# Relation tables of a graph layer: two node tiles at a time on the two 64-row halves of the array

## The diff under test

A pair of tiles is transposed by one transpose, so that the first tile's features lie on partitions 0 to 63 and the second's on 64 to 127. The relation weights are loaded twice, once on each half of the partitions, and the table matmul of the first tile of a pair uses the lower 64 rows, that of the second the upper 64. One root matmul serves both tiles, with a 128 by 128 block-diagonal weight. The bias leaves the matmul: it is loaded to all partitions and added by VectorE as the root product is copied to `acc`. The row of ones goes. The number of table matmuls, their order by tile, the copies out of PSUM and the stores stay.

```diff
@@ -1017,28 +1017,32 @@
 
 def relation_nodes(nc, mem, dram, tag, w_all, root_b, rectify):
     ctx = ExitStack()
+    PAIRS = UNIT // 2
     with ctx:
         sb = lambda name, shape, dt=F32: ctx.enter_context(nc.sbuf_tensor(f"{tag}_{name}", shape, dt))
-        w_sb = sb("w", [C, R * C])
-        root_sb = sb("root", [C + 1, C])
+        w_sb = sb("w", [2 * C, R * C])
+        root_sb = sb("root", [2 * C, 2 * C])
+        bias = sb("bias", [P, C])
         h = sb("h", [P, 2, UNIT * C])
-        h_turned = sb("h_turned", [C + 1, 2, UNIT * P])
+        h_turned = sb("h_turned", [2 * C, 2, PAIRS * P])
         table = sb("table", [P, 2, UNIT, R * C])
-        turn_ps = [ctx.enter_context(nc.psum_tensor(f"{tag}_turn_ps{j}", [C, UNIT * P], F32)) for j in range(2)]
+        turn_ps = [ctx.enter_context(nc.psum_tensor(f"{tag}_turn_ps{j}", [2 * C, PAIRS * P], F32)) for j in range(2)]
         root_ps = [ctx.enter_context(nc.psum_tensor(f"{tag}_root_ps{j}", [P, 512], F32)) for j in range(2)]
         table_ps = [ctx.enter_context(nc.psum_tensor(f"{tag}_table_ps{j}", [P, R * C], F32)) for j in range(UNIT)]
         sem = mem.sems
         weights, started, turned, copied = sem["load"], sem["act_done"], sem["pe_done"], sem["act_done2"]
         made, rooted, table_copied, released = sem["pe_done2"], sem["pe_done3"], sem["dve_done3"], sem["act_done4"]
-        ones_set, acc_set = sem["made"], sem["dve_done2"]
+        acc_set = sem["dve_done2"]
         source = mem.acc if rectify else mem.xs
         block = ctx.enter_context(nc.Block())
         rows = dram["relation_table"].rearrange("(n r) c -> n (r c)", r=R)
 
         @block.sync
         def _(sp):
-            load_weights(sp, mem, [(w_sb[:, :], w_all), (root_sb[:, :], root_b)])
+            load_weights(sp, mem, [(w_sb[0:C, :], w_all), (w_sb[C:2 * C, :], w_all), (root_sb[:, :], root_b[0:2 * C, :]),
+                                   (bias[:, :], root_b[2 * C:2 * C + 1, 0:C].to_broadcast([P, C]))])
             store_units(sp, mem, table_copied, released, rows, lambda s: table[:, s, :, :], per=UNIT)
 
         @block.scalar
@@ -1052,13 +1056,13 @@
                 for s in range(2):
                     act.wait_ge(*unit_done(turned, s, i))
                     act.wait_ge(*unit_done(rooted, s - 2, i))
-                    nc.scalar.activation(h_turned[0:C, s, :], turn_ps[s][:, :], ACT.Copy).then_inc(copied.sem, 1)
+                    nc.scalar.activation(h_turned[:, s, :], turn_ps[s][:, :], ACT.Copy).then_inc(copied.sem, 1)
 
         @block.vector
         def _(dve):
-            nc.vector.memset(h_turned[C:C + 1, :, :], 1.0).then_inc(ones_set.sem, 1)
             credit_units(dve, [acc_set])
             credit_units(dve, [table_copied], UNIT)
+            dve.wait_ge(weights.sem, weights.at(64))
             with dve.Fori(0, UNITS // 2) as i:
                 for s in range(2):
                     dve.wait_ge(*unit_done(released, s - 2, i))
@@ -1066,29 +1070,37 @@
                         dve.wait_ge(made.sem, made.at(2 * UNIT + UNIT * s + t + 1) + 2 * UNIT * i)
                         nc.vector.tensor_copy(table[:, s, t, :], table_ps[t][:, :]).then_inc(table_copied.sem, 1)
                     dve.wait_ge(*unit_done(rooted, s, i))
-                    nc.vector.tensor_copy(mem.acc[:, unit_columns(2 * i + s)], root_ps[s][:, 0:UNIT * C]).then_inc(acc_set.sem, 1)
+                    nc.vector.tensor_tensor(mem.acc[:, unit_columns(2 * i + s)].rearrange("p (t c) -> p t c", c=C),
+                                            root_ps[s][:, 0:UNIT * C].rearrange("p (t c) -> p t c", c=C),
+                                            bc(bias[:, :], 1, UNIT), ALU.add).then_inc(acc_set.sem, 1)
 
         @block.tensor
         def _(pe):
-            pe.wait_ge(weights.sem, weights.at(32))
-            pe.wait_ge(ones_set.sem, ones_set.at(1))
+            pe.wait_ge(weights.sem, weights.at(64))
             credit_units(pe, [turned, rooted])
             credit_units(pe, [made], UNIT)
             with pe.Fori(0, UNITS // 2) as i:
                 for s in range(2):
-                    turn_unit(nc, mem, pe, s, i, started, copied, turned, h[:, s, :], turn_ps[s])
+                    pe.wait_ge(*unit_done(started, s, i))
+                    wait_apart(pe, mem, *unit_done(copied, s - 2, i))
+                    for q in range(PAIRS):
+                        ins = nc.tensor.transpose(turn_ps[s][:, q * P:(q + 1) * P], h[:, s, q * 2 * C:(q + 1) * 2 * C], mem.ident[:, :])
+                    ins.then_inc(turned.sem, 1)
                 for s in range(2):
                     pe.wait_ge(*unit_done(copied, s, i))
                     pe.wait_ge(*unit_done(acc_set, s - 2, i))
-                    for t in range(UNIT):
-                        turned_t = h_turned[:, s, t * P:(t + 1) * P]
-
-                        pe.wait_ge(table_copied.sem, table_copied.at(2 * UNIT + UNIT * (s - 1) + t + 1) + 2 * UNIT * i)
-                        nc.tensor.matmul(table_ps[t][:, :], turned_t[0:C, :], w_sb[:, :], start=True, stop=True).then_inc(made.sem, 1)
-                        ins = nc.tensor.matmul(root_ps[s][:, t * C:(t + 1) * C], turned_t, root_sb[:, :], start=True, stop=True)
+                    for q in range(PAIRS):
+                        for half in range(2):
+                            t, lanes = 2 * q + half, slice(half * C, (half + 1) * C)
+
+                            pe.wait_ge(table_copied.sem, table_copied.at(2 * UNIT + UNIT * (s - 1) + t + 1) + 2 * UNIT * i)
+                            nc.tensor.matmul(table_ps[t][:, :], h_turned[lanes, s, q * P:(q + 1) * P], w_sb[lanes, :],
+                                             start=True, stop=True).then_inc(made.sem, 1)
+                        ins = nc.tensor.matmul(root_ps[s][:, q * P:(q + 1) * P], h_turned[:, s, q * P:(q + 1) * P],
+                                               root_sb[:, :], start=True, stop=True)
                     ins.then_inc(rooted.sem, 1)
 
-    weights.passed(32), ones_set.passed(1)
+    weights.passed(64)
     units_passed([started, turned, copied, rooted, released, acc_set])
     units_passed([made, table_copied], UNIT)
 
@@ -2167,6 +2179,13 @@
     features[:, :E] = a["edge_attr_32"].T
     zeros = np.zeros(C, np.float32)
     w1 = a["L1_gnn_W1"]
+
+    def twice(w, b):
+        both = np.zeros((2 * C + 1, 2 * C), np.float32)
+        both[0:C, 0:C], both[C:2 * C, C:2 * C] = w, w
+        both[2 * C, 0:C], both[2 * C, C:2 * C] = b, b
+        return both
+
     w_edge = np.zeros((GROUP * FE, GROUP * C), np.float32)
     for u in range(GROUP):
         w_edge[u * FE:(u + 1) * FE, u * C:(u + 1) * C] = w1[:, 2 * C:].T
@@ -2192,8 +2211,8 @@
     given = {
         "dst": edges(a["dst"], NO_NODE), "src": edges(a["src"], PAD_SRC), "typ": edges(a["edge_type_8"], 0),
         "ew": edges(a["edge_weight"], 0), "x": x, "features": features,
-        "rel_w1": a["L0_gnn_W1"].transpose(1, 0, 2).reshape(C, R * C), "rel_root1": rows(a["L0_gnn_root1"], a["L0_gnn_b1"]),
-        "rel_w2": a["L0_gnn_W2"].transpose(1, 0, 2).reshape(C, R * C), "rel_root2": rows(a["L0_gnn_root2"], a["L0_gnn_b2"]),
+        "rel_w1": a["L0_gnn_W1"].transpose(1, 0, 2).reshape(C, R * C), "rel_root1": twice(a["L0_gnn_root1"], a["L0_gnn_b1"]),
+        "rel_w2": a["L0_gnn_W2"].transpose(1, 0, 2).reshape(C, R * C), "rel_root2": twice(a["L0_gnn_root2"], a["L0_gnn_b2"]),
         "msg_w": np.concatenate([rows(w1[:, :C].T, zeros), rows(w1[:, C:2 * C].T, a["L1_gnn_b1"])], 1),
         "w_edge": w_edge, "w2_msg": rows(a["L1_gnn_W2"].T, a["L1_gnn_b2"]),
         "w_ih": rows(a["L1_gnn_w_ih"].T, a["L1_gnn_b_ih"]), "w_hh": rows(a["L1_gnn_w_hh"].T, a["L1_gnn_b_hh"]),
```

## The computation

```python
def rgcn_conv(x, src, dst, edge_type, W, root, bias):
    seg = edge_type * N + dst
    msg = x[src]
    sums = jax.ops.segment_sum(msg, seg, num_segments=R * N)
    cnt = jax.ops.segment_sum(jnp.ones((src.shape[0],), x.dtype), seg, num_segments=R * N)
    mean = (sums / jnp.maximum(cnt, 1)[:, None]).reshape(R, N, C)
    agg = jnp.einsum('rnc,rcd->nd', mean, W)
    return agg + x @ root + bias
x = rgcn_conv(node_emb, src, dst, edge_type, W1, root1, b1)
x = jax.nn.relu(x)
x = rgcn_conv(x, src, dst, edge_type, W2, root2, b2)
```

## The kernel as it stood

| what | value |
|---|---|
| device time, median of 3 | 18911.53 us |
| span of the profiled execution | 18867.9 us |
| TensorE matmul busy | 11675.8 us (62%) |
| VectorE busy | 8363.6 us (44%) |
| GpSimd busy | 11953.7 us (63%) |
| queue q1 hardware_dynamic (all stores by the sync engine among it) | 110.69 MB, 2.2% of 16 engines' span |
| issues of relation_table<-rel_table | 52 of 1024.0 KB |

### One profiled run, no edit

One profiled execution on the slowest core, in us unless ns is written; L12 is line 12 of the kernel. 1 busy time (PEld: TensorE's weight loads), 2 busy tenths in 40 slices (PEclk: granted clock), 3 DMA queues, 4 the chain that ended last, 5 costly groups with the idle time before them and its releaser, 6 DMA issues. The chain is left out here.

```text
span 18867.9 us, 262406 instructions
## 1 busy us (share of the span) xinstructions
PE 11675.8 (62%) x52581; PEld 10269.5 (54%) x52582; DVE 8363.6 (44%) x36945; ACT 3081.3 (16%) x8612; POOL 11953.7 (63%) x12452
## 2 busy tenths in 40 slices
PE   3788888633336888874444453333533337989996
PEld 2378887333335777763444333333433335888886
DVE  5444443333333333315666523333233333777877
ACT  0023332000001222220000000000100002555553
POOL 1067776377775777716777657777477772666664
PEclk9999999999998877855555555555555555555555
DMA  0111112111113222211111211112111111111113
GB/s 18 47 34 26 26 26 32 60 26 26 26 26 32 39 39 39 39 8 31 26 26 26 24 25 26 26 26 25 23 26 26 26 26 23 32 32 32 33 32 29
DMA packets 597083, 553.53 MB, mean 29 GB/s; under 512 B 310495, under 2 KB 370824, under 8 KB 596872
## 3 DMA queue, kind: packets, MB, share of 16 engines
q0 software_dynamic: 398224, 441.00, 14.9%
q1 hardware_dynamic: 198650, 110.69, 2.2%
HBM read 474.25 MB, written 76.52 MB: 29 GB/s over the span
## 5 line engine op out<-in xcount | busy, mean ns | idle before, releaser
L482 POOL DMA_INDIRECT gin_rows<-node_table,gin_index_now x5280 | 5013.7, 950 | 2464.3 <-issue 1603.3
L607 PE MATMUL gin_ps<-gin_rows,gin_onehot 128*128 128x64 f32 x10560 | 2599.6, 428 | 3957.4 <-DMA gin_rows<-node_table,gin_index_now 3957.4
L482 POOL DMA_INDIRECT rel_rows<-relation_table,rel_index_now x3524 | 3336.3, 947 | 2248.7 <-ACT rel_index_now L502 1193.8
L607 PEld LDWEIGHTS gin_ps<-gin_rows,gin_onehot 128*128 128x128 f32 x10560 | 2351.3, 328 | 4222.6 <-DMA gin_rows<-node_table,gin_index_now 4222.6
L533 DVE TENSOR_TENSOR acc<-acc,gin_ps 128x64 f32 x5280 | 1136.3, 215 | 3839.1 <-PE gin_ps L607 3838.2
L1543 POOL DMA_INDIRECT sheaf_rows<-sheaf_table,sheaf_index_now x1792 | 1857.4, 1037 | 1229.0 <-ACT sheaf_index_now L1648 680.6
L482 POOL DMA_INDIRECT msgp_rows<-message_table,msgp_index_now x1764 | 1666.8, 945 | 705.2 <-issue 518.7
L533 DVE TENSOR_TENSOR acc<-acc,rel_ps 128x64 f32 x3520 | 767.9, 218 | 2551.5 <-PE rel_ps L607 1483.6
L544 DVE TENSOR_SCALAR gin_onehot<-iota,gin_drel_now,gin_weight_now 128x128 f32<-128x128 f32 x5280 | 1848.2, 361 | 0.2 <-issue 0.2
L607 PE MATMUL rel_ps<-rel_rows,rel_onehot 128*128 128x64 f32 x3520 | 865.0, 427 | 1375.1 <-DMA rel_rows<-relation_table,rel_index_now 1375.1
L607 PEld LDWEIGHTS rel_ps<-rel_rows,rel_onehot 128*128 128x128 f32 x3520 | 783.9, 328 | 1456.2 <-DMA rel_rows<-relation_table,rel_index_now 1271.8
(11 more groups left out here) (329 smaller groups left out, 20666.8 us busy)
## 6 DMA issues: line engine op xcount, KB each, us to landing
gin_rows<-node_table,gin_index_now POOLq DMA_INDIRECT x5280
rel_rows<-relation_table,rel_index_now POOLq DMA_INDIRECT x3524
relation_table<-rel_table SPq DMA_DIRECT2D x52, 1024.0 KB
sheaf_rows<-sheaf_table,sheaf_index_now POOLq DMA_INDIRECT x1808
msgp_features<-in_features SPq DMA_DIRECT2D x1764, 16.0 KB
msgp_rows<-message_table,msgp_index_now POOLq DMA_INDIRECT x1764
node_table<-mlp_staged SPq DMA_DIRECT2D x52, 128.0 KB
sheaf_table<-shf_staged SPq DMA_DIRECT2D x26, 192.0 KB
```

The source lines that it names most:

```text
L482: nc.gpsimd.indirect_dma_start(out=rows[:, slot * width:(slot + 1) * width], out_offset=None, in_=table, in_offset=bass.IndirectOffsetOnAx ...
L607: ins = nc.tensor.matmul(ps[j % RING][:, u * C:(u + 1) * C], onehot[:, slot, :], rows[:, slot * C:(slot + 1) * C], start=True, stop=True)
```

## Forecast, written ahead of the run

The prediction took TensorE to bound both table stages: a turn falls from 22.67 to 15.6 us, 26 turns save 184 us, and longer weight loads return about 3, giving 18732 us, 8 times in 10 between 18650 and 18823.

## Measured

New time over old: 0.9823, so faster.

| | device time, median | executions |
|---|---|---|
| before | 18910.97 us | 4 (18896.34 to 18920.58) |
| after | 18572.46 us | 4 (18570.47 to 18574.65) |

The ratio is 0.9823, with a 95% interval of 0.9809 to 0.9837: 338.5 us less, against the 179 us forecast from the earlier median.

What follows compares the result with a forecast made beforehand.

Steps and rivals of the forecast that it cites:

- The step on the clock: In both table stages: TensorE is busy 238.76 of 245 us at full clock, so what it saves there shortens the kernel.
- The step on the overlap: Table passes of a pair: only the lower half's second and upper half's first run together, a pair taking 3.57 instead of 5.24 us.
- the prediction's own price for whole overlap: Case that the halves' table passes run together wholly: a pair takes 2.72 us and the kernel about 18640 us.
- its slower turn: The table loop's turn after the change, 4 x 3.57 + 1.3 = 15.6 us, with 7.8 us for a unit's store.
- The estimate without overlap: Case that no table passes of a pair overlap: a pair takes 4.42 us and the kernel about 18817 us.
- The strongest way to slower: In the table stages both halves working bring the granted clock to 0.5: a pair about 7.1 us, the kernel about 19130.

## Looking back

### Why the prediction was wrong

**The side was right, the size was not.** The forecast was 18732 us (18650 to 18823); the kernel took 18572.46 us, ratio 0.9823 with an interval of 0.9809 to 0.9837.

**The main cause of the measured gain is TensorE's clock.** The kernel before ran its two table stages at 1.2 GHz, though TensorE was busy nearly all of the time; the kernel after runs them mostly at 2.4 GHz (the first stage has two stretches at 1.2 GHz, of 3.4 and 6.8 us, after it has risen at 710.5 us), because its two halves work side by side. The changed kernel reordered so that the two halves never run side by side stayed at 1.2 GHz and took 18765.12 us, ratio 0.9946. The changed kernel with each table matmul on all 128 rows, half of them with zero weights, so that no two can overlap, rose to 2.4 GHz and took 18517.75 us, ratio 0.9827. The old kernel with nothing changed but the depth of its table matmuls, 128 rows with zero weights on the added 64, took 18551.79 us, ratio 0.9832: nearly the whole gain, with no pairs, halves or merges. Of these kernels, those that had all 128 rows in use while they made tables, by depth or by two halves at once, rose to 2.4 GHz, and those that made them on 64 rows at a time did not. Depth also hides weight loads: a tile of the old kernel with deep tables took 2.18 us instead of 2.62 while still at 1.2 GHz, by estimate about 90 of its 323 us.

**The step on the clock failed.** The prediction read "full clock" from the printed granted clock of 1.00 and kept one clock for before and after. The trace before has no clock record until 5914.9 us, and the row prints 1.00 until there is one. At 1100 to 2000 us the same gather code kept TensorE busy for 780.68 us under a printed 1.00 before, and for 779.70 us under 0.50 after. The durations told it: a pass of 512 columns (a float32 matmul is two passes) took 0.855 us before and about 0.43 us in the later runs. The Trainium skill, "TensorE: Matmul & The Clock Gate", section "What's actually happening", gives 1.2 GHz for an idle array and 2.4 GHz for a busy one, by how busy it has lately been. Here an array that the profile calls busy for 238.76 of 245 us stayed at 1.2 GHz; the measurement decides, and a busy share in the profile doesn't prove the high clock. The Trainium skill, "TensorE: Matmul & The Clock Gate", section "Seeing it yourself", warns against full trust in the clock's records in a trace. No run here shows a false record; what misled was the stretch ahead of the first one.

**The step on the overlap failed too.** The prediction let only two of a pair's four passes meet, for a pair of 3.57 us, and put the chance elsewhere that the halves run together wholly, at 2.72 us. They do: at 1.2 GHz the changed kernel stepped a pair of tiles in 2.74 us, four passes in the time of two. The Trainium skill, "TensorEngine Tiling (Array Packing)", section "Key Properties", says that different tiles of the array can load weights and multiply in parallel; the trace agrees, with the four passes in 2.08 us. The passes of one float32 matmul don't hold back the neighbour on the other rows. By the prediction's own price for whole overlap, 18640 us, this step makes 92 of the 160 us by which the forecast was too high; the other 68 us need the clock.

**The stores became the limit.** The prediction took about 3.9 us plus landing for the store of a unit (4 tiles) and called it hidden, which was right for its slower turn. With both effects TensorE could step a unit in about 3.5 us, but the stores go one at a time and a unit stepped every 4.79 us. With each store split in two and two in flight, a unit stepped every 3.45 us and the ratio fell to 0.9793. This is also why overlap hardly shows in the time of the change: the variant with deep tables and no overlap had the same ratio, 0.9827.

**Overlap and clock are not two shares that add up.** The clock without overlap brought the whole gain, in the kernel with all 128 rows in every table matmul. It would by estimate do so on 64 rows too: with the halves apart a unit took 9.36 us at 1.2 GHz, and half of that, 4.7 us, is already under the 4.79 us of the stores. Overlap alone at 1.2 GHz would by estimate give 2 x 2.74 + 0.7 = 6.2 us a unit (0.7 is a unit's share of the 1.35 us in which a turn's tiles are transposed), 5.1 less than 11.30, or about 265 us over 52 units. Overlap alone wasn't tried, since side by side the halves also raised the clock, so what it would bring is not shown.

**The estimate without overlap was right in size.** Had the halves not overlapped, the merges of transposes and roots would have left 4.42 us a pair and saved about 94 us, by the prediction. The sum started from measured durations, so the wrong name for the clock did no harm here. With the halves kept apart a pair took 4.43 us and the kernel 110 us less than before beside it. The strongest way to slower, a clock brought down to half by the two halves, could not happen: the kernel before already ran there, and the halves brought it up.

**The sum.** A unit stepped every 11.30 us before and 4.79 us after, so 50 steps give 326 us; the first gather of the next layer starts 325.2 us earlier (5579.3 against 5904.5 us). The timed difference is 338.5 us, but that of the two profiled spans is 299.2 us: some 26 us are given back after that point, 21 of them in the longest gather pass (8570.9 to 15603.7 us before, 8251.7 to 15305.1 us after), and the profiled span of before, 18867.9 us, lies under all its timed executions. Why these differ was not examined.

### What to carry to other kernels

Check a printed clock against the duration of one matmul of known columns before you build on it, above all ahead of the first clock record. Where matmuls use 64 of the 128 rows and TensorE sets the pace, see whether it runs at 1.2 GHz; filling the other rows, even with zero weights, may double the rate, and two tiles on the two halves bring overlap on top. Rows in use are not enough by themselves: the gather pass behind the tables, whose matmuls also use 128 rows, kept TensorE busy for 779.70 of 900 us and stayed at 0.50. Then look for what binds next: here stores waited out one by one, which two in flight relieved.

### What was not expected of the hardware

- TensorE stayed at 1.2 GHz through 13 turns of nearly gapless matmuls on 64 and 65 rows, and rose when the same tables were made with all 128 rows in use. Zero weights on the added rows did as well (the time fell to 0.9832 of before).
- Two float32 matmuls on different 64-row halves run together with both their passes: 2.08 us for four passes of 512 columns at 1.2 GHz, 1.13 us at 2.4 GHz.
- The clock row prints 1.00 until the first record, which stood at 5914.9 us before and at 710.5 us after. From there on the row can be used: the passes halved at 710.5 us as well.
- With tables on all 128 rows the weight load of the next matmul ran under the table passes, which it did not with 64 rows: 2.18 us a tile instead of 2.62 at 1.2 GHz.
